# Loading output and expert weights behind the first transposes of x, and the router two steps later, in a fused cross-attention and expert-layer kernel

### What is the reference?

```python
def attention(query, key, value):          # query = layernorm(x), key = value = ctx
    Q = query @ Wq + bq                    # 1024 -> 32 heads of 32
    K = key @ Wk + bk                      # 1024 -> 8 heads of 32
    V = value @ Wv + bv
    w = softmax(Q K^T / sqrt(32))          # four query heads share a key head
    return (w V) @ Wo + bo
def experts(x):                            # x = layernorm(x)
    scores = (x @ Wq_w.T) @ keys.T         # router: 1024 -> 16 -> 64
    gate = softmax over the top 16 scores, zero elsewhere
    z = (x @ A_w.T) as (64 experts, 8) * gate
    return (z as 512) @ B_w.T * 2.0
x = x + attention(layernorm(x)); x = x + experts(layernorm(x))
```

### What does the change do?

The loads of the output weights, bo, the router's keys and the expert weights are issued at the end of SyncE's iteration -1 and not near its beginning. On TensorE the router's R, r, S and the transpose of z stand two steps further on, at steps 17, 19, 21 and 28; the wait for the transposed x1, which R carried, now stands ahead of the first A product as well.

```diff
-TURN_AT = {8: "O0", 9: "O1", 12: "X0", 13: "X1", 15: "R", 17: "r", 19: "S", 26: "z", 40: "m", 50: "k"}
+TURN_AT = {8: "O0", 9: "O1", 12: "X0", 13: "X1", 17: "R", 19: "r", 21: "S", 28: "z", 40: "m", 50: "k"}
@@ sync, iteration(i)
                 if at(i, FIRST):
                     key_value_weights()
-                    other_weights()
                 if "c" in on:
...
                 if "a" in on:
                     stack_queries(i, on, 1)
+                if at(i, FIRST):
+                    other_weights()
@@ tensor, linear_step(i, on, step)
                 if unit == 2 and "d" in on:
+                    if k == 0:
+                        pe.wait_ge(*turned(i, "X0"))
+                        pe.wait_ge(*turned(i, "X1"))
                     project(i, "A", x1t_h, x1t_l, high[WA], low[WA], k, KT - 1, k)
```

### Where does the old version spend its time?

How to read it: one execution, slowest core, us unless ns; L and a number is a source line. 1 busy time by engine, 2 the same in 40 slices (tenths; PEclk the granted TensorE clock), 3 DMA queues, 4 the chain that set the end, 5 groups by cost and what they waited for, 6 DMA issues and landing times.

```text
span 1852.3 us, 45559 instructions
## 1 busy us (share of the span) xinstructions
PE 1623.5 (88%) x16896; PEld 1163.1 (63%) x16896; DVE 1266.2 (68%) x2773; ACT 810.4 (44%) x1736; POOL 394.0 (21%) x324
## 2 busy tenths in 40 slices
PE   0646599999999999999999999999999999999887
PEld 0635366776666667766666677666666677666553
DVE  5575467766777677667777776677777766777663
ACT  3154544444444444444444444444444444444440
POOL 3112422212222122112221221122212211222000
PEclk9867799999999999999999999999999999999989
DMA  9210122112222221122222211222222112221100
GB/s 374 73 49 24 40 76 67 46 56 71 68 74 74 62 66 50 51 72 67 74 74 62 67 50 51 73 67 73 74 64 66 53 48 71 67 73 52 41 24 23
DMA packets 125442, 125.31 MB, mean 68 GB/s; under 512 B 82363, under 2 KB 107067, under 8 KB 123740
## 3 DMA queue, kind: packets, MB, share of 16 engines
q1 hardware_dynamic: 125404, 124.79, 22.6%
HBM read 66.01 MB, written 16.78 MB: 45 GB/s over the span
## 4 chain that ended last, share of the span: by engine, by line
PE 51%; DVE 27%; issue 12%; ACT 8%; POOL 1%; DMA 1%; DVEq 1%; SPq 0%; ACTq 0%; POOLq 0%
PE lin L442 25%; PE lin L457 12%; DVE score_max L735 5%; DVE wkv_raw L756 3%; PE probs_t L562 3%; DVE exp_bias L740 3%; PE turn L424 3%; DVE kv_low L808 3%; ACT wkv_raw L1120 2%; DVE stats L709 2%; PE scores L545 2%; ACT wkv_raw L1091 2%; PE pv L578 2%; DVE wkv_raw L725 1%; DVE x_in L718 1%
## 5 line engine op out<-in xcount | busy, mean ns | idle before, releaser
L1120 ACT ACTIVATE wkv_raw<-scores,exp_bias,exp_scale 128x128 f32<-128x128 f32 x1024 | 384.7, 456 | 218.8 <-DVE exp_bias L740 217.2
L457 PE MATMUL lin<-xt_h,wq_space 128*128 128x128 f16 x4096 | 390.6, 222 | 0.0
L457 PE MATMUL lin<-xt_l,wq_space 128*128 128x128 f16 x2048 | 372.0, 222 | 0.0
L442 PE MATMUL lin<-wo_space,wkv_raw 128*128 128x512 f16 x1536 | 366.3, 381 | 2.4 <-DVE b_space L895 2.4
L457 PEld LDWEIGHTS lin<-xt_h,wq_space 128*128 128x128 f16 x4096 | 322.7, 99 | 2.4
L1108 ACT ACTIVATE wkv_raw<-probs_t 128x512 f16<-128x512 f32 x256 | 152.2, 594 | 381.9 <-PE probs_t L562 381.8
L442 PEld LDWEIGHTS lin<-wo_space,wkv_raw 128*128 128x128 f16 x1536 | 144.7, 98 | 146.3 <-issue 7.3
L457 PEld LDWEIGHTS lin<-xt_l,wq_space 128*128 128x128 f16 x2048 | 203.4, 99 | 0.0
L1266 POOL TENSOR_TENSOR rstd<-var_eps,minus_half 128x1 f32<-128x1 f32 x64 | 36.0, 562 | 767.2 <-DVE var_eps L714 760.4
L442 PE MATMUL lin<-a_space,wkv_raw 128*128 128x512 f16 x768 | 189.4, 379 | 0.0
L735 DVE TENSOR_REDUCE score_max<-scores 128x4 f32<-128x512 f32 x256 | 175.4, 685 | 16.0 <-PE scores L545 11.0
(11 more groups left out here) (132 smaller groups left out, 2819.7 us busy)
## 6 DMA issues: line engine op xcount, KB each, us to landing
x_in<-x SPq DMA_DIRECT2D x32, 512.0 KB, 3.6
ctx_raw<-ctx_t SPq DMA_DIRECT2D x32, 512.0 KB, 4.0
qt<-qf_h SPq DMA_DIRECT2D x512, 32.0 KB, 1.9
wq_space<-x SPq DMA_DIRECT2D x31, 512.0 KB, 3.3
out<-wo_space SPq DMA_DIRECT2D x31, 512.0 KB, 2.9
qt<-qf_l SPq DMA_DIRECT2D x256, 32.0 KB, 1.9
wq_space<-wq SPq DMA_DIRECT2D x4, 1024.0 KB, 10.1
wo_space<-wo SPq DMA_DIRECT2D x4, 1024.0 KB, 22.8
```

The source lines that it names most:

```text
L442: m = pe.matmul(lin[b][:, :], lhs[:, k, :], rhs[:, block, :], start=(k == 0 and n == 0), stop=(k == last and n == 2))
L457: m = pe.matmul(dst, w[:, KT * h + n, e * P:(e + 1) * P], t[:, n, :], start=False, stop=(n == KT - 1 and p == 2))
L1120: e = act.activation(probs[:, g % 2, head], scores[g % 2][:, head], ACT.Exp, bias=exp_bias[:, g % 2, j:j + 1], scale=exp_scale[:, 0:1])
```

### How long did it take before?

| what | value |
|---|---|
| median of 3 runs | 1851.99 us (1850.06 to 1852.83) |
| the profiled execution's own time, its span | 1854.05 us, 1852.3 us |
| mean granted clock of TensorE | 0.97 |
| PE, DVE, ACT, POOL busy | 88%, 68%, 44%, 21% of the span |
| chain that ended last | PE 51%, DVE 27%, issue 12%, ACT 8% |
| waits of PE: pv (L578) for DVE L756 | 89.8 us in 69 waits |
| waits of PE: lin (L454) for the transposed x | 52.2 us in 2 waits, longest 47.0 us |
| waits of PE: turn (L424) for DVE L725 | 48.2 us in 31 waits, longest 2.3 us |

### What was expected?

The prediction took TensorE's start and its waits for VectorE's in-order work to set the time: 1852 - 15.5 + 29 x 2.1 = 1897 us. It forecast 1896 us, between 1865 and 1912.

### What happened to the run time?

Run time went up by 4.0%.

The kernel became slower: 1928.01 us (median of 4 runs, 1925.18 to 1929.09) against 1852.41 us beside it (median of 4, 1850.06 to 1856.56), a ratio of 1.0403 with a 95% interval of 1.0381 to 1.0425. The forecast was 1896 us, between 1865 and 1912.

A forecast was written before the change was run, and what follows sets the result against it.

The forecast's parts named there:

- z: Transpose of z in each tile: 2.1 us later, no slack at head 4's low half, TensorE waits about 2 us more.
- The scores: Router's scores S in each tile: top-k about 1.4 us later, head 3's product with V waits about 0.7 us.
- The sum of 2.1 us a tile: Net loss in each of about 29 tiles, with 0.4 us off in some for removed gaps at r and S.
- The start: Before the first tile: with the loads moved back, TensorE starts earlier and everything behind moves up by 15 to 16 us.
- No later wait gives it back: Rest of each tile: TensorE and VectorE stand equally late, and no later wait of either recovers the loss.
- The way to the other side: VectorE's later waits swallow the shift; a tile loses under 0.3 us, ending at 1843 us; faster had chance 0.11.

### Why the prediction missed on size

The prediction had the direction, slower, but not the size. The main cause of the 76 us is the order of work on VectorE: two results that come later from TensorE, the router's scores S and the transpose of z, hold what stands behind them there, above all the low halves of the probabilities of heads 3 and 4, for which TensorE itself waits before its products with V. In the tile read it waits 0.79 us and 1.92 us there, where it did not wait before. Each of the 29 tiles that this touches takes 3.0 us more, 87 us, and the earlier start gives back about 11 us in the profiled run.

**z.** The prediction said that the transpose of z comes 2.1 us later, that VectorE reaches head 4's low half as much later, and that TensorE has no slack there and waits about 2 us. This held: the wait is 1.92 us, and with z alone moved a tile took 2.0 us more and the kernel 1912.61 us (3.2% over the kernel before). It is the order and not the work: with the whole change in place, but with VectorE taking the statistics of x while it waits for z, the kernel took 1876.67 us, 51 us under the whole change. The Trainium skill states in "PSUM — Partial Sum Buffer", section "Engine vs sequencer instructions", that the queues of ScalarE, VectorE and GpSimd are strictly first in, first out. The trace agrees: VectorE stood idle for 2.63 us before z's low half, with the statistics of x behind it; put ahead of it, they ran in that time, and the wait at head 4 was gone.

**The scores.** The prediction gave the late scores S a wait of about 0.7 us at head 3, then took about 0.4 us off for gaps in TensorE's work at two of the router's products (r and S) that would go. This is the step that failed: it netted to 0.3 us, and less in the sum, which took 2.1 us a tile where its own terms (2.0, 0.7, less 0.4) make 2.3. The tile lost 0.95 us there: 0.79 us of wait, and 0.16 us because the product behind the wait no longer overlaps with the one before. Two things were wrong. The scores reach VectorE 2.0 us later and not 1.4 us (5.38 us behind head 2's scores before, 7.34 us after). And there was nothing to take off: TensorE's rows before the change show no gap at r, and 0.09 us at S, which is there after the change too; the 0.3 us between two groups of A products ahead of S hold the twelve short products of head 2 with V. From head 2's scores to the sixth step of A TensorE took 7.24 us before and 7.23 us after. With R, r and S alone moved, a tile took 1.3 us more and the kernel 1892.21 us (2.0% over). With z alone moved it was 2.0 us more. The sum of 2.1 us a tile should have been 3.0 us, which is 26 us of the 31 us by which the forecast's sum of 1897 us fell short.

**The start.** The prediction moved everything up by 15 to 16 us. TensorE's first product came 16.2 us earlier and the first projection (Q0) left it 14.3 us earlier, but the second tile's transposes only 10.7 us (67.5 us against 78.2 us). Most of the step between is GpSimd's reduction for the router's weights: it began 0.14 us behind the end of VectorE's maximum before, 2.97 us behind it after. With the loads alone moved it began 1.08 us behind, the second tile's transposes came 12.3 us earlier, and the kernel gained 12.6 us (1842.14 against 1854.78 us). So this term was 3 to 5 us too large, and "everything behind moves up" was too wide.

**No later wait gives it back.** This held. The tile grew by what the stretch between head 2's scores and the first B product grew, 3.00 us.

**The way to the other side**, that VectorE's waits swallow the shift, did not come: VectorE's idle time lies before z (2.63 us after the change), head 3's low half lies ahead of that idle time and head 4's behind z.

**The clock**, which the prediction left out, is no part of the loss. The mean granted clock fell from 0.970 to 0.958, and B products took 413 instead of 381 ns, about 20 us of busy time. But tiles with a drop took 55.68 and 55.69 us and tiles without one 55.69 and 55.79 us, and with z alone moved seven tiles in a row with a drop took 54.78 us on average and nine in a row without one 54.80 us.

### What carries over to other kernels?

Moving a small product on TensorE moves all that its consumer engine has queued behind the result; look there for the next thing that TensorE itself waits for, and at how much slack it had. Where the consumer idles before a late result, work that does not need it belongs ahead of it: one such swap gave back 51 of 87 us here. A gap between two rows is one only if no other work of that engine stands between them, and a lower clock or a longer busy time is a loss only if the tiles that show it are longer.

### What did the runs show of the hardware?

TensorE's clock fell to the lower level, 1.2 GHz, in a loop in which TensorE is busy for 50 to 51 us of a tile of 55.7 us: in 13 of 26 tiles in a row, with the whole change and with z alone moved. In one such tile of the kernel after, TensorE took up its products at 526.97 us behind the wait of 1.92 us at head 4; the granted clock was 1.00 until 527.0 us, 0.50 from 527.5 to 530.5 us and 1.00 again from 531.0 us. This is part of it:

```profile
529.00:531.00 2.00, 2.00 (x8) 0.75 (x7) 1.90 (x2) 0.00 (x0) 2.00 (x2) 0.55 0.00 0
```

In the four kernels without that wait (before, the loads alone, the scores alone, the statistics ahead of z) it stayed at 2.4 GHz in all of the 26.

A small VectorE operation (L808, 128x2, 0.17 us in the first tile) took 1.78 us beside a GpSimd subtraction of 2.35 us, and 0.54 us where it started later beside the same subtraction; it ended with it, within 0.03 us, both times. The Trainium skill states in "SBUF — State Buffer", section "Who interferes with whom", that VectorE and GpSimd share a pair of SBUF ports, that one instruction holds it to its end and blocks the other, and that `tensor_scalar`, which this operation is, can be one that needs it. The ends of the two operations agree with that. The first tile of the kernel before does not: there the same operation took 0.17 us in the middle of another GpSimd operation on the context, so which GpSimd operations hold it stays open:

```profile
76.72 2.95 POOL L1324 TENSOR_SCALAR ctx_h<-ctx_raw 128x1024 fp32r<-128x1024 f32 x1
...
78.03 0.17 DVE L808 TENSOR_SCALAR kv_low<-kv_max_all 128x2 f32<-128x2 f32 x1
```

It is what hid the clock: measured from GpSimd's subtraction, the small operation started 1.25 us later in the tile with a drop, and it still ended with the subtraction.

GpSimd's second reduction across partitions began at 52.5 to 53.5 us in all three profiled runs with the loads moved, whether VectorE's maximum before it ended at 49.2, 51.4 or 50.5 us, and the queues of the moved loads ran dry at about 52 us:

```profile
51.00:51.50 0.50, 0.50 (x3) 0.41 (x2) 0.00 (x0) 0.00 (x0) 0.00 (x0) 0.50 1.13 164
51.50:52.00 0.50, 0.50 (x3) 0.41 (x2) 0.00 (x0) 0.00 (x0) 0.00 (x0) 0.50 0.67 129
52.00:52.50 0.50, 0.50 (x3) 0.41 (x2) 0.00 (x0) 0.00 (x0) 0.00 (x0) 0.50 0.29 51
52.50:53.00 0.50, 0.50 (x2) 0.40 (x2) 0.00 (x0) 0.00 (x0) 0.00 (x0) 0.58 0.03 8
```

(The kernel after; the last two columns are the DMA share and GB/s.) That something which this reduction needs waits behind those transfers fits these times, but no run took the traffic away, so it stays open.
